# An attention kernel with an exact top-k threshold: GpSimd computes its first distances without waiting for VectorE's check, and VectorE repairs them where the check fails

## The diff under test

POOL no longer waits for `exact` ahead of its distances. DVE reads the flag after its sixth evacuation instead of after its second. If the flag is set, DVE waits until POOL has its first four distance tiles done, runs one loop of a rewritten search (two bounds, one step by half a Newton distance kept within the bounds, the middle from the third turn on; fewer drains, none between most of the eight counts), and then computes the numbers that follow from `e5` and `p`, and the first four distance tiles, once more. The order of all else on each engine is kept.

```diff
@@ POOL, iteration @@
                 if do_c:
-                    pool.wait_ge(exact, k)
-                    pool.sem_inc(passed_pool, 1)
+
                     nc.gpsimd.tensor_scalar(below[:, :], e5[:, :], 0.0, None, ALU.is_lt)
...
@@ DVE, the search: exact_counts, judge, narrow, settle, half_newton and the old search go @@
+                def search():
...
                     for t in range(T):
-                        nc.vector.tensor_scalar(Y[t % YRING][:, :], zo[:, t, :], at_t[:, t:t + 1], None, ALU.is_gt,
+                        if t == YRING:
+                            dve.drain()
+                        nc.vector.tensor_scalar(Y[t % YRING][:, :], zo[:, t, :], p[:, t:t + 1], None, ALU.is_gt,
                                                 ALU.add, accum_out=cnt[:, t:t + 1])
-                        dve.drain()
...
+                def measure_again():
...
+                    for t in range(YRING):
+                        nc.vector.tensor_scalar(Y[t][:, :], zo[:, t, :], y_scale[:, t:t + 1], y_bias[:, t:t + 1],
+                                                ALU.mult, ALU.add)
+                    dve.drain()
@@ DVE, iteration @@
                     for t in range(2):
                         evacuate(t)
+                if do_a:
+                    for t in range(2, 6):
+                        evacuate(t)
                 if do_c:
                     dve.wait_ge(flag_ready, k)
                     dve.sem_inc(passed_dve, 1)
                     load_flag()
                     with dve.If(dve.snap(bad) > 0):
+                        dve.wait_ge(sel_ready, k)
+                        dve.wait_ge(y_ready, T * (k - 1) + YRING)
+                        dve.sem_inc(passed_dve, 1)
                         dve.drain()
                         nc.vector.tensor_scalar(lo[:, :], shift[old][:, :], 0.25, None, ALU.mult)
...
-                        narrow()
-                        half_newton()
...
-                        exact_counts(p)
...
+                        with dve.While(lambda: dve.snap(bad) > 0):
+                            search()
                         dve.drain()
+                        measure_again()
-                    dve.drain().then_inc(exact, 1)
-                if do_a:
-                    for t in range(2, 6):
-                        evacuate(t)
 
                 if do_c:
                     turn_y(0)
```

More of the change, by code:

```diff
@@ L626, in attend @@
         lo, hi, wide, tol = sb("lo", [P, T]), sb("hi", [P, T]), sb("wide", [P, T]), sb("tol", [P, T])
-        pick = sb("pick", [P, T], I32)
+        pick, pick_hi = sb("pick", [P, T], I32), sb("pick_hi", [P, T], I32)
+        edge_hi, middle, turns = sb("edge_hi", [P, T]), sb("middle", [P, T]), sb("turns", [P, T])
         half_c = sb("half_c", [P, T])
@@ L658, in attend @@
         flag_ready = sem("flag_ready")
-        exact = sem("exact")
         y_ready = sem("y_ready")
@@ L1020, in reduce_flag @@
                     return nc.vector.reduce_max(bad_int[:, :], bad_row[:, :], AX_X)
-                def exact_counts(at_t):
+                def search():
+                    nc.vector.tensor_scalar(pick[:, :], e5[:, :], float(REACH), None, ALU.is_gt)
+                    nc.vector.tensor_scalar(pick_hi[:, :], e5[:, :], -float(REACH), None, ALU.is_lt)
+                    nc.vector.tensor_tensor(tnew[:, :], e5[:, :], shift[old][:, :], ALU.mult)
+                    nc.vector.tensor_scalar(turns[:, :], turns[:, :], 1.0, None, ALU.add)
+                    dve.drain()
+                    nc.vector.copy_predicated(lo[:, :], pick[:, :], p[:, :])
+                    nc.vector.copy_predicated(hi[:, :], pick_hi[:, :], p[:, :])
+                    nc.vector.scalar_tensor_tensor(tnew[:, :], tnew[:, :], 0.5 * SPACING, p[:, :], ALU.mult, ALU.add)
+                    dve.drain()
+                    nc.vector.tensor_tensor(wide[:, :], hi[:, :], lo[:, :], ALU.subtract)
+                    nc.vector.tensor_scalar(pick[:, :], turns[:, :], 2.5, None, ALU.is_gt)
+                    dve.drain()
+                    nc.vector.scalar_tensor_tensor(edge[:, :], wide[:, :], MARGIN, lo[:, :], ALU.mult, ALU.add)
+                    nc.vector.scalar_tensor_tensor(edge_hi[:, :], wide[:, :], 1.0 - MARGIN, lo[:, :], ALU.mult, ALU.add)
+                    nc.vector.scalar_tensor_tensor(middle[:, :], wide[:, :], 0.5, lo[:, :], ALU.mult, ALU.add)
+                    dve.drain()
+                    nc.vector.tensor_tensor(tnew[:, :], tnew[:, :], edge[:, :], ALU.max)
+                    nc.vector.copy_predicated(turns[:, :], pick[:, :], iota8[:, :, 0])
+                    dve.drain()
+                    nc.vector.tensor_tensor(tnew[:, :], tnew[:, :], edge_hi[:, :], ALU.min)
+                    dve.drain()
+                    nc.vector.copy_predicated(tnew[:, :], pick[:, :], middle[:, :])
+                    nc.vector.tensor_copy(pick_hi[:, :], miss[:, :])
+                    dve.drain()
+                    nc.vector.copy_predicated(p[:, :], pick_hi[:, :], tnew[:, :])
+                    dve.drain()
@@ L1023, in exact_counts @@
                     for t in range(T):
-                        nc.vector.tensor_scalar(Y[t % YRING][:, :], zo[:, t, :], at_t[:, t:t + 1], None, ALU.is_gt,
+                        if t == YRING:
+                            dve.drain()
+                        nc.vector.tensor_scalar(Y[t % YRING][:, :], zo[:, t, :], p[:, t:t + 1], None, ALU.is_gt,
                                                 ALU.add, accum_out=cnt[:, t:t + 1])
-                        dve.drain()
-                    nc.vector.tensor_scalar(e5[:, :], cnt[:, :], 0.5 - KEEP, None, ALU.add)
@@ L1028, in exact_counts @@
                     dve.drain()
-                def judge():
+                    nc.vector.tensor_scalar(err[:, :], cnt[:, :], 0.5 - KEEP, None, ALU.add)
+                    dve.drain()
+                    nc.vector.copy_predicated(e5[:, :], pick_hi[:, :], err[:, :])
+                    dve.drain()
                     nc.vector.tensor_tensor(miss_sq[:, :], e5[:, :], e5[:, :], ALU.mult)
+                    nc.vector.tensor_tensor(tnew[:, :], wide[:, :], tol[:, :], ALU.is_le)
                     dve.drain()
@@ L1033, in judge @@
                     nc.vector.tensor_scalar(miss[:, :], miss_sq[:, :], WINDOW, None, ALU.is_gt)
[L1034 to L1047, removed]
@@ L1049, in settle @@
-                def settle():
-                    nc.vector.tensor_tensor(tnew[:, :], wide[:, :], tol[:, :], ALU.is_le)
                     dve.drain()
@@ L1056, in settle @@
                     nc.vector.copy_predicated(e5[:, :], pick[:, :], half_c[:, :])
+                    nc.vector.copy_predicated(miss[:, :], pick[:, :], iota8[:, :, 0])
                     dve.drain()
[L1058 to L1073, removed]
-                        half_newton()
[L1076 to L1092, removed]
-                    exact_counts(p)
-                    nc.vector.copy_predicated(e5[:, :], pick[:, :], err[:, :])
-                    dve.drain()
-                    judge()
-                    narrow()
-                    settle()
                     reduce_flag()
@@ L1101, in search @@
                     load_flag()
+                def measure_again():
+                    nc.vector.tensor_scalar(below[:, :], e5[:, :], 0.0, None, ALU.is_lt)
+                    nc.vector.tensor_scalar(inc[:, :], p[:, :], ULP, None, ALU.mult)
+                    dve.drain()
+                    nc.vector.tensor_tensor(inc[:, :], inc[:, :], below[:, :], ALU.mult)
+                    nc.vector.tensor_scalar(unscale[:, :], below[:, :], -2 * SMALL, SMALL, ALU.mult, ALU.add)
+                    nc.vector.tensor_scalar(y_scale[:, :], below[:, :], 2 * SMALL, -SMALL, ALU.mult, ALU.add)
+                    nc.vector.tensor_scalar(side[:, :], below[:, :], -2.0, 1.0, ALU.mult, ALU.add)
+                    dve.drain()
+                    nc.vector.tensor_tensor(tref[:, :], p[:, :], inc[:, :], ALU.add)
+                    nc.vector.tensor_tensor(place[:, :], side[:, :], e5[:, :], ALU.mult)
+                    dve.drain()
+                    nc.vector.tensor_tensor(y_bias[:, :], unscale[:, :], tref[:, :], ALU.mult)
+                    nc.vector.tensor_scalar(place[:, :], place[:, :], -0.5, None, ALU.add)
+                    dve.drain()
+                    nc.vector.tensor_scalar(unscale[:, :], below[:, :], 2.0 / SMALL, -1.0 / SMALL, ALU.mult, ALU.add)
+                    for t in range(YRING):
+                        nc.vector.tensor_scalar(Y[t][:, :], zo[:, t, :], y_scale[:, t:t + 1], y_bias[:, t:t + 1],
+                                                ALU.mult, ALU.add)
+                    dve.drain()
                 def drop(t):
@@ L1159, in iteration @@
                         nc.vector.tensor_scalar(tol[:, :], shift[old][:, :], TINY, None, ALU.mult)
+                        nc.vector.tensor_copy(turns[:, :], iota8[:, :, 0])
                         dve.drain()
```

(10 more changed lines are left out.)

## The program it belongs to

```python
scores = einsum('bhnd,bhmd->bhnm', q, k) / sqrt(hd)      # 16 batches, 8 heads, 1024 x 1024
threshold = top_k(scores, 512)[0][..., -1:]
scores = where(scores < threshold, -1e9, scores)
out = einsum('bhnm,bhmd->bhnd', softmax(scores), v)      # then Wo, a residual, and a gated FFN
```

## Where the time went without the edit

| what | value |
|---|---|
| time before, median of 3 runs | 6458.01 us (6445.81 to 6458.14) |
| the profiled execution's own time | 6447.76 us |
| its span in the profile | 6446.0 us |
| busy over the span: PE, DVE, ACT, POOL | 4869.0, 4913.0, 5027.7, 3435.0 us |
| busy in 3000 to 3600 us: PE, DVE, ACT, POOL | 468.66, 489.44, 552.17, 379.39 us |
| granted PE clock, mean | 0.874 |

### One profiled run, no edit

How to read it: one execution, slowest core, us unless ns; L and a number is a source line. 1 busy time by engine, 2 the same in 40 slices (tenths; PEclk the granted TensorE clock), 3 DMA queues, 4 the chain that set the end, 5 groups by cost and what they waited for, 6 DMA issues and landing times. The chain is left out here.

```text
span 6446.0 us, 105175 instructions
## 1 busy us (share of the span) xinstructions
PE 4869.0 (76%) x24652; PEld 2261.9 (35%) x24652; DVE 4913.0 (76%) x8051; ACT 5027.7 (78%) x8882; POOL 3435.0 (53%) x6900
## 2 busy tenths in 40 slices
PE   7876676777777777777777777677777777767888
PEld 4443222333332332323333333233333333325665
DVE  6674877888887888878888888788788788755665
ACT  3434988999998998989999999899999899852333
POOL 2222655666665655656666666566666566542221
PEclk9888888988888888888888889888888898878899
DMA  4342111111111111111111111111111111113332
GB/s 147 141 164 97 49 42 46 48 49 50 51 50 41 49 51 41 50 43 49 50 49 51 50 48 48 47 48 48 48 51 50 42 51 50 41 38 110 113 115 76
DMA packets 398148, 400.03 MB, mean 62 GB/s; under 512 B 206320, under 2 KB 273904, under 8 KB 397296
## 3 DMA queue, kind: packets, MB, share of 16 engines
q1 hardware_dynamic: 397296, 391.50, 19.4%
HBM read 288.36 MB, written 102.24 MB: 61 GB/s over the span
## 5 line engine op out<-in xcount | busy, mean ns | idle before, releaser
L946 ACT ACTIVATE sign_out<-Z,tneg 128x1024 bf16<-128x1024 f32 x3072 | 3510.0, 1144 | 189.4 <-DVE Z L1117 163.5
L1117 DVE TENSOR_SCALAR_CACHE_REDUCE Z<-ps_s,shift_in 128x1024 f32<-128x1024 f32 x1024 | 1299.4, 1280 | 602.7 <-PE ps_s L1235 559.5
L806 POOL TENSOR_SCALAR Y<-Z,y_scale,y_bias 128x1024 f32<-128x1024 f32 x1024 | 1398.7, 1373 | 221.7 <-issue 180.1
L969 ACT ACTIVATE PR<-ps_d 128x512 f32<-128x512 f32 x2048 | 1211.7, 592 | 357.5 <-PE ps_m L1268 202.3
L1252 PE MATMUL ps_d<-qa,ka 128*128 128x512 bf16 x2048 | 873.5, 427 | 759.3 <-DVE M L1107 624.1
L1268 PE MATMUL ps_m<-PR,v_in 128*64 128x512 f32 x4096 | 1160.7, 646 | 347.5 <-ACT PR L969 347.5
L1128 DVE MAX8 cand<-Y 128x8 f32<-128x1024 f32 x1024 | 1234.5, 1215 | 0.0
L1233 PE MATMUL ps_s<-ka,qa 128*128 128x512 bf16 x2048 | 885.3, 432 | 204.8 <-DVE Z L1117 158.6
L1123 DVE TENSOR_SCALAR Y<-Y 128x1024 int32<-128x1024 int32 x1024 | 776.6, 758 | 191.1 <-POOL Y L806 191.1
L1257 PEld LDWEIGHTS ps_d<-identb,M 128*128 128x128 bf16 x8192 | 705.3, 107 | 599.8 <-issue 203.7
L1257 PE MATMUL ps_d<-identb,M 128*128 128x128 bf16 x8192 | 881.5, 236 | 0.0
(11 more groups left out here) (173 smaller groups left out, 5377.3 us busy)
## 6 DMA issues: line engine op xcount, KB each, us to landing
qa<-q_parts SPq DMA_DIRECT2D x512, 128.0 KB
ka<-k_parts SPq DMA_DIRECT2D x256, 128.0 KB
ka<-k_parts SPq DMA_DIRECT2D x512, 64.0 KB
qb<-q_parts SPq DMA_DIRECT2D x256, 128.0 KB
kb<-k_parts SPq DMA_DIRECT2D x512, 64.0 KB
q_parts<-p_qp SPq DMA_DIRECT2D x16, 1536.0 KB, 5.2
k_parts<-p_kp SPq DMA_DIRECT2D x16, 1536.0 KB, 5.2
att<-oT SPq DMA_DIRECT2D x256, 66.0 KB
```

The costliest lines, as they stand in the source:

```text
L806: nc.gpsimd.tensor_scalar(Y[t % YRING][:, :], zo[:, t, :], y_scale[:, t:t + 1], y_bias[:, t:t + 1], ALU.mult, ALU.add).then_inc(y_ready, 1)
L946: nc.scalar.activation(sign_out[t % 2][:, :], source[:, t, :], ACT.Sign, bias=at[:, t:t + 1], scale=BELOW, accum_out=acc[r][:, t:t + 1]).t ...
L969: nc.scalar.activation(PR[j % PRING][:, :], ps_d[j % DB][:, :], ACT.Exp, scale=SCALE).then_inc(exp_done, 1)
L1117: nc.vector.tensor_scalar(zn[:, t, :], ps_s[t % 2][:, :], shift_in[old][:, t:t + 1], None, ALU.add, ALU.max, accum_out=top[:, t:t + 1]).th ...
```

## On the chip

The edit hardly moved the run time (+0.5%).

The kernel became slower: 6484.98 us median of 5 runs (6479.67 to 6499.25) against 6454.29 us before (6445.81 to 6458.14, five runs with the three of the table above among them), a ratio of 1.005 with the 95% interval 1.0035 to 1.0065.

What follows compares the result with a forecast made beforehand. DVE's tail, from evacuations to threshold, was taken to set the middle stage's pace. 108 us off in some 120 iterations without a search, less 16 us for eight searches, gave 92 us off, 6366 us, range 6285 to 6455 us.

Steps and rivals of the forecast that it cites:

- The iterations without a search: Middle stage, some 120 iterations without a search: net 0.9 us shorter each, 108 us in all.
- What bounds the stage: Middle stage: a microsecond off DVE's tail, evacuations to threshold, shortens an iteration until ACT has no wait left.
- What POOL's lead is worth: DVE's 1.4 us wait per iteration for POOL's late distance tile: POOL about 6 us ahead removes 1.2 us.
- What the flag costs in its new place: Flag reading on DVE before the seventh evacuation: about 0.85 us, 0.70 us of waiting to hide it, 0.3 us charged.
- The search: Eight searches, now behind six evacuations: four more DVE tiles, fewer drains; 2 us worse each, 16 us in all.
- The strongest way to the other side: DVE's busiest stretch: register loads and jump over the search cost 2 us an iteration; kernel then about 6530 us.
- POOL's earlier distances: Rival in the experiments: POOL's early distances slow DVE or PE; iterations without a search stay at 38.9 us; no chance given.
- ACT with PE alone: Rival in the experiments: ACT and PE alone set the pace, a shorter DVE tail returns nothing; no chance given.

## Afterwards

### Why the prediction was wrong

The prediction was 6366 us, 88 us faster than measured before; the kernel became 31 us slower.

The iterations without a search were to become 108 us shorter in all; in the profiled executions they became 24 us longer. The eight with one were to become 16 us longer and became 29.

**The main cause of the outcome is the place of four register loads.** They read the flag from SBUF into DVE's registers. In the program of the kernel before they stand behind the second evacuation, but they ran while DVE was still at its masks, and cost nothing that can be seen. Behind the sixth evacuation they stop DVE for 1.47 us in each iteration, in the stretch in which its own operations follow one another. With the wait for the flag, these loads and their sum moved back behind the second evacuation, the branch and everything else left as changed, the kernel took 6330.10 us in place of 6484.98, and an iteration without a search 37.60 us in place of 38.89.

**What bounds the stage: right.** The prediction held that DVE's tail, from the evacuations to the threshold, sets the pace, and that ACT waits through PE for it. Loads issued a second time, which showed as 2.1 us more on DVE, made an iteration 2.0 us longer; with the gap gone, ACT's wait for PE's distances fell from 16.5 to 4.4 us in 600 us, below the 14.0 of the kernel before.

**What POOL's lead is worth: the size right, 1.2 us forecast and 1.1 measured, but in part by luck.** With the loads early an iteration without a search takes 37.60 us against 38.69 before; with the flag's read and the search both behind the second evacuation, as before, it takes 37.55. No run gave POOL its lead and left all else as it was. The 1.2 us were to come from DVE's wait for a late distance tile. That wait, ahead of the seventh tile's bit flip, went from 1.31 to 0.86 us only: the fifth and sixth tiles wait for DVE's first rankings, and POOL's other work still stands between them and the seventh. The rest was not forecast: the eight bit flips themselves became shorter, by 0.4 us together (758 to 711 ns each), DVE's waits for PE at the third to fifth evacuations by 0.3 and the way from the pick to the next first evacuation by 0.15, while the wait at the seventh evacuation grew by 0.3.

**What the flag costs in its new place: the step that failed.** I took 0.85 us, from the end of the second evacuation to POOL's release, as the price of reading the flag, less 0.70 us of waiting to hide it in, and charged 0.3. It cost 1.3. The 0.85 us were not the loads at all. The rows by line of the same iteration of the kernel before show it (DVEq is DVE's instruction stream itself, with its loads, branches and drains; durations least/median/longest in ns, then the first and the last start):

```profile
L1011 DVEq TENSOR_LOAD <-bad_int x4: 309/414/522, 3031.6 to 3033.0; - x4
L1117 DVE TENSOR_SCALAR_CACHE_REDUCE Z<-ps_s,shift_in x2: 1279/1280/1281, 3033.6 to 3034.8; 128x1024 f32<-128x1024 f32 x2
L1154 DVEq COMPARE_BRANCH  x1: 72/72/72, 3033.6 to 3033.6; - x1
L1181 DVEq DRAIN  x1: 96/96/96, 3036.7 to 3036.7; - x1
```

The four loads are over before the first of the two evacuations (L1117) starts, and the branch stands at that start. From the branch to the drain that it jumps to 2.8 us pass, on average over 117 iterations (2.67 to 3.15), and the end of this jump past the search, the drain and the signal to POOL are what stuck out behind the second evacuation. On the way out of a search, with DVE idle, the old kernel shows the same stretch once more, 2.76 us on average. The changed kernel, whose search is one loop in place of four passes written out, has no such jump: from its branch to the first bit flip 0.4 us pass. Its loads, however, are no longer hidden. In an iteration of the changed kernel whose sixth evacuation starts at 3231.09, when PE releases it, and whose first bit flip starts at 3233.77:

```profile
L1010 DVEq TENSOR_LOAD <-bad_int x4: 310/521/607, 3231.2 to 3233.0; - x4
L1154 DVEq COMPARE_BRANCH  x1: 72/72/72, 3233.5 to 3233.5; - x1
```

DVE's instruction stream ran ahead of the masks and of two evacuations that waited for nothing; it did not run ahead of the sixth evacuation, which waits for PE, and the loads begin 0.11 us behind its start. The Trainium skill bears on this in its page Perfetto Trace Analysis, section Sequencer Loop: engine instructions are put into a queue, while the sequencer itself starts control instructions. The trace agrees: the loads have records of their own beside the masks and beside the sixth evacuation, and of 2.1 us of loads and sum 1.47 showed behind an evacuation of 1.2 us.

The 0.70 us of waiting to hide the read in were there: without the gap the seventh evacuation waits 0.74 us, with it not at all. That leaves about 0.7 of the 1.3 us. The rest came as longer waits for PE at the third and fourth evacuations (0.44 us) and a longer way from the pick to the first (0.13); why PE came later there is not shown. The granted PE clock in 3000 to 3600 us, a mean over its two levels of 1.2 and 2.4 GHz as a share of the higher, was 0.89 before, 0.88 after and 0.91 with the loads early; no run held it fixed, so a part may be the clock's. Against POOL's lead of 1.1 us, 1.3 us for the flag leave iterations 0.2 us longer, 24 us in 119.

**The search: right direction, size missed.** I expected 2 us more for each of the eight, 16 us. The surplus of a search iteration over an ordinary one went from 19.6 to 23.0 us, 3.4 us each, 27 us in all. The repair of the first four tiles is the larger part: without it search iterations fell by 4.1 us and the kernel took 6445.28 us. Fewer drains and a shorter way out of the search (on average 2.80 us of idle DVE in place of 5.25) gave some of that back.

**The strongest way to the other side** was named as register loads and the jump costing 2 us an iteration, 6530 us; by the prediction's own terms (2 us less the 1.2 of POOL's lead in 120 iterations, and 16 us for the searches) it would be about 6570. It was the right mechanism in two thirds of that size; of its two parts only the loads count. Without any flag read an iteration is 37.50 us, with the loads hidden and the branch in place 37.60. The Trainium skill's page Advanced Engine Details and Errata, section Control Flow Timing, gives about 108 ns for a compare-and-branch; in the trace this branch's own record is shorter, 54 to 74 ns, and behind the sixth evacuation it runs under that evacuation, so the 0.1 us are no measure of it.

Two rivals fell. POOL's earlier distances do not slow the others: with them kept and the whole flag read, the search with it, put back behind the second evacuation the kernel took 6364.12 us. And ACT with PE alone is not the limit, for the same reason.

### What to carry to other kernels

The price of reading a value into an engine's registers is set by where it stands: issue the loads behind operations that are already released, so that they run while these are worked off, and leave only the branch at the place where the value is needed. When a piece of work is moved off a place where it cost nothing, don't take its price from what showed there: what sticks out may be something else, here the end of a jump. Look up the records of the work itself, and ask whether the operation ahead of the new place waits for another engine, for then the loads begin only with it. A rare path is not free: eight searches, each 3.6 us dearer, lost 29 us, more than the 24 us that 119 ordinary iterations lost.

### What the runs showed of the hardware

Four loads of one word each from SBUF into VectorE's registers, with their sum, take 2.1 us (3.59 less 1.47 us of gap), about half a microsecond a load; a single load's record lasts 0.31 to 0.96 us in the changed kernel, the median 0.52. They cost nothing where VectorE has released work ahead of them: in the kernel before they ended 0.2 us before the first evacuation started, on average, though they stand two evacuations further on in the program. Behind an evacuation that waits for PE they started 0.11 us after it did, in each of 117 iterations.

A branch past the search may be cheap or dear. In the kernel before 2.8 us passed from the branch to the next instruction of VectorE's stream (2.67 to 3.15 in each of 117 iterations); in the changed kernel, with the search written once in place of four times, 0.4 us to the next operation. Whether the length of the code that is passed makes the difference was not tried.

The end of the searched loop, where the flag is loaded and the loop is left, left VectorE idle for 5.25 us on average before and 2.80 after. Loads and sum take 2.0 us of either; before, another 2.76 us lie between the branch out of the search and the next instruction, and after there is no such stretch.
